# The second expert layer's first token lists are built inside the decay attention loop

**Profile.** One profiled execution on the slowest core, in us unless ns is written; L12 is line 12 of the kernel. 1 busy time (PEld: TensorE's weight loads), 2 busy tenths in 40 slices (PEclk: granted clock), 3 DMA queues, 4 the chain that ended last, 5 costly groups with the idle time before them and its releaser, 6 DMA issues. The chain is left out here.

```text
span 1065.4 us, 27416 instructions
## 1 busy us (share of the span) xinstructions
PE 971.5 (91%) x10446; PEld 661.7 (62%) x10446; DVE 765.0 (72%) x1604; ACT 730.6 (69%) x1473; POOL 439.4 (41%) x582
## 2 busy tenths in 40 slices
PE   5989999999999998985999988999999999689994
PEld 3333333333333333465999976787878888589994
DVE  6699999999999999768733545666666676673343
ACT  4658888888888888743566657676777777455653
POOL 3653221122222111152577533555555553147762
PEclk9889999999999999998999999999999999889997
DMA  2134111111111110071113312121214221021132
GB/s 76 62 113 134 54 31 32 33 33 40 42 42 32 32 32 2 3 237 32 58 51 109 98 50 105 41 81 41 81 42 159 101 100 42 11 60 51 54 95 87
DMA packets 42151, 68.68 MB, mean 64 GB/s; under 512 B 10088, under 2 KB 21096, under 8 KB 40104
## 3 DMA queue, kind: packets, MB, share of 16 engines
q1 hardware_dynamic: 34424, 55.12, 16.1%
q0 software_dynamic: 4992, 10.23, 3.5%
q10 hardware_dynamic: 2608, 1.58, 0.5%
HBM read 51.79 MB, written 14.68 MB: 62 GB/s over the span
## 5 line engine op out<-in xcount | busy, mean ns | idle before, releaser
L807 ACT ACTIVATE PB<-S 128x512 f32<-128x512 f32 x576 | 307.9, 597 | 71.5 <-PE S L613 66.6
L934 DVE TENSOR_REDUCE mx<-S 128x2 f32<-128x1024 f32 (+1 forms) x192 | 207.6, 1127 | 7.6 <-PE S L599 7.6
L875 POOL TENSOR_SCALAR_AFFINE_SELECT PB<-PB 128x512 f32<-128x512 f32 x128 | 79.0, 636 | 304.3 <-ACT PB L807 304.3
L648 PE MATMUL PV<-PB,VP 128*32 128x256 f32 (+2 forms) x2432 | 177.7, 379 | 0.5 <-POOL PB L875 0.5
L1708 DVE TENSOR_TENSOR m_hs<-m_gs,m_UP 128x512 f32<-128x512 f32 x78 | 53.6, 687 | 116.4 <-ACT m_gs L1578 113.0
L613 PE MATMUL S<-W 50*128 50x512 bf16 (+3 forms) x768 | 124.1, 328 | 5.0 <-ACT PB L807 4.2
L599 PE MATMUL S<-W 48*128 48x512 bf16 (+3 forms) x640 | 94.3, 326 | 12.9 <-DVE mx L930 4.9
L1445 POOL DMA_INDIRECT yd_rows<-m_ys,m_target x78 | 76.8, 985 | 57.6 <-DVE m_ys L1715 46.3
L1439 POOL DMA_INDIRECT m_xs<-xn_rows,m_source x78 | 75.7, 971 | 56.5 <-DVE m_source L1264 31.8
L648 PEld LDWEIGHTS PV<-PB,VP 128*32 128x32 f32 x2432 | 51.6, 108 | 69.7 <-issue 60.2
L599 PEld LDWEIGHTS S<-W 48*128 48x128 bf16 x640 | 26.8, 94 | 107.7 <-issue 45.1
(11 more groups left out here) (386 smaller groups left out, 1885.2 us busy)
## 6 DMA issues: line engine op xcount, KB each, us to landing
d_LQ<-l_rows SPq DMA_DIRECT2D x15, 1024.0 KB, 4.8
W<-qk_parts SPq DMA_DIRECT2D x210, 32.0 KB
qk_parts<-OT SPq DMA_DIRECT2D x24, 256.0 KB, 3.0
W<-qk_parts SPq DMA_DIRECT2D x30, 96.0 KB
W<-in_L_ffn_w_gate SPq DMA_DIRECT2D x1, 2048.0 KB, 9.4
W<-in_L_ffn_w_up SPq DMA_DIRECT2D x1, 2048.0 KB, 14.5
xn_rows<-m_XN SPq DMA_DIRECT2D x8, 256.0 KB, 2.3
m_GA<-yd_rows SPq DMA_DIRECT2D x8, 256.0 KB, 3.8
```

The costliest lines, as they stand in the source:

```text
L648: ins = nc.tensor.matmul(PV[32 * u:32 * u + 32, shift + col:shift + end], VP[:, g, kb, u // 2, :], PB[:, slot, col:end], start=(kb == 0 an ...
L807: nc.scalar.activation(PB[:, j % NPB, :], S2[:, j % 3, :], ACT.Exp, scale=SC).then_inc(exp_done, 1)
L875: nc.gpsimd.affine_select(out=tri, in_=tri, compare_op=ALU.is_ge, fill=0.0, base=0, pattern=[[0, U], [1, P]], channel_multiplier=-1).then_ ...
L934: nc.vector.reduce_max(mx[:, g % 2, c, :, heads[0], qb], S1[:, b, :, 0:w], AX.X)\
```

**Timings so far.**

| what | value |
|---|---|
| time, median of 3 runs | 1068.81 us |
| time of the profiled execution | 1067.18 us |
| its span | 1065.4 us |
| PE (TensorE) busy | 971.5 us, 91% |
| DVE (VectorE) busy | 765.0 us, 72% |
| ACT (ScalarE) busy | 730.6 us, 69% |
| POOL (GpSimd) busy | 439.4 us, 41% |
| mean granted clock of TensorE | 0.971 |
| PE busy in 905 to 922 us (last step) | 13.78 of 17 us, granted clock 0.90 |
| PE busy in 922 to 940 us (between the layers) | 9.06 of 18 us, granted clock 0.72 |

**Task.**

```python
x = x + diff_attention(layernorm(x))     # 16 heads, causal softmax twice
x = x + ffn(layernorm(x))                # expert layer, first time
x = x + decay_attention(layernorm(x))    # 16 heads of 64, chunked scan with decay
x = x + ffn(layernorm(x))                # expert layer, second time

def ffn(x):                              # 2048 tokens, 8 experts, 128 -> 512 -> 128
    scores = softmax(x @ router_w.T)
    w, ids = top_k(scores, 2); w = w / w.sum(-1)
    out = 0
    for e in range(8):
        h = silu(x @ w_gate[e]) * (x @ w_up[e])
        out += weight_of(e, w, ids) * (h @ w_down[e])
    return out
```

**Patch.** The first round of lists of the second expert layer moves into steps 9 to 15 of the decay loop: the counts' products into step 9, VectorE's operations in pieces behind the choice of experts of each step, the list products into step 13. The normalised rows of the first 8 tiles are written by ScalarE in steps 13 and 14, with a reciprocal square root that VectorE guesses from the bits and GpSimd refines in step 10, and are stored in step 14. GpSimd issues the eight gathers in step 15. The tables of the lists lie in the part of the expert weights' buffer that is unused in the loop, so only the two halves of weights that were overwritten (1 MB each; before, four were loaded in steps 10 to 13) are loaded, in step 15. In the expert layer these parts are skipped if `ready` is given, and 2 unread transposes stand where 24 stood.

```diff
 def decay_attention(...)
+                def first_counted():
+                    pe.wait_ge(best_d, FIRST_MARKED)
+                    first_counts(nc, COUNTS, route).then_inc(counted, 1)
+
+                def first_listed():
+                    pe.wait_ge(ready["placed"], 2)
+                    for n, k in enumerate((1, 0)):
+                        last = list_products(nc, SOURCES, ready["place"], ready["marks"], k, n == 0, n == 1)
+                    last.then_inc(ready["iv_done"], 1)
+
                 def project_out(t, half_updates):
                     pe.wait_ge(yt_copied, t * 2 + 2)
                     pe.wait_ge(supd_done, half_updates)
+                    if t == CPS:
+                        first_counted()
+                    elif t == NT - 4:
+                        first_listed()
...
 SyncE
-                    if t in (10, 11, 12, 13):
-                        front["load_again"](sp, t - 10)
...
+                    if t == NT - 2:
+                        sp.wait_ge(early_rows, CPS)
+                        sp.dma_start(ready["rows_out"], ready["rows"]).then_inc(rows_stored, 16)
+                    elif t == NT - 1:
+                        sp.wait_ge(lists_read, 1)
+                        for k in range(2):
+                            front["load_again"](sp, k)
...
 ScalarE, step
                         exp_decay(t, b, 1)
+                    if t in (CPS + 5, CPS + 6):
+                        rows_of_sequence(4 * (t - CPS - 5), 4 * (t - CPS - 4))
...
 GpSimd, step
                         state_decayed(t, 1)
+                    if t == CPS + 2:
+                        roots(0, 1)
                     mask(t, 2)
+                    if last:
+                        gathers(0, ready["early"] // 2)
                     if t < NT - 2:
                         keys_decayed(t + 1, 1 - b)
+                    if t == CPS + 2:
+                        roots(1, 3)
                     mask(t, 3)
...
                         mask(t + 1, 0)
+                    else:
+                        gathers(ready["early"] // 2, ready["early"])
...
 VectorE, add_out
+                    if t == CPS:
+                        dve.wait_ge(counted, 1)
+                        places.link(nc.vector.tensor_copy(tmp["ranks"], COUNTS))
+                    elif t == NT - 4:
+                        dve.wait_ge(ready["iv_done"], 1)
+                        places.link(nc.vector.tensor_copy(lists["iv"][:, :, 0:ready["slots"]], ...))
...
+                def lists_inside(t):
+                    if t == CPS + 1:
+                        guess()
+                    elif t == CPS + 2:
+                        tiles_of_experts(nc, places, lists, tmp, tmp["ranks"])
+                        first_bounds(nc, places, lists)
+                    elif t == CPS + 3:
+                        ranks_placed(...); rows_placed(...); slots_and_lanes(nc, places, tmp)
+                    elif t == CPS + 4:
+                        dve.wait_ge(root_step, 12)
+                        nc.vector.scalar_tensor_tensor(out=tmp["shift"], ...).then_inc(moved, 1)
+                        marks(1)
+                        lanes(1)
+                    elif t == CPS + 5:
+                        marks(0)
+                        lanes(0)
+                    elif t == CPS + 6:
+                        make_sources(...)
+                        first_experts(...)
+                    elif t == CPS + 7:
+                        make_targets(...)
+                        nc.vector.tensor_copy(tmp["turn"], tmp["half"]).then_inc(lists_read, 1)
...
                         choose(t - 2)
+                    lists_inside(t)
                     combine(t, b, 2)
...
 def moe(..., ready=None, later_choice=False)
-                first_counts(nc, RCA, route).then_inc(rca_done, 1)
+                if ready is None:
+                    first_counts(nc, RCA, route).then_inc(rca_done, 1)
...
-                products(IVA, place_a, marks_a, 0)
-                for _ in range(24):
+                if ready is None:
+                    products(IVA, place_a, marks_a, 0)
+                for _ in range(24 if ready is None else 2):
                     nc.tensor.transpose(GP[:, 1, 0:P], ident[:], ident[:])
                 pe.wait_ge(experts_loaded, loads)
...
-            return EARLY if s < LISTED else min(EARLY + 1 + 2 * (s - LISTED), s + 9, SLOTS)
+            return EARLY if s < LISTED else min(s + 9, SLOTS)
```

More of the change, by code:

```diff
@@ L15 @@
 LAMBDA_INIT = 0.8 - 0.6 * math.exp(-0.3 * (2 - 1))
+ROOT_GUESS = float(0x5F3759DF)
 LN_EPS = 1e-5
@@ L1135, in list_tables @@
     lists["counts"] = alloc("counts", [P, 2, E])
-    lists["sover"] = alloc("sover", [1, SLOTS, 3 * E])
     lists["etab"] = alloc("etab", [1, SLOTS], U32)
@@ L1188, in list_products, with tiles_of_experts @@
     return last
-def first_bounds(nc, chain, lists, tmp, RC):
+def tiles_of_experts(nc, chain, lists, tmp, RC):
     E, HT = Router.E, Router.NT // 2
     n = RC[:, HT * E:(HT + 1) * E]
-    over, counts, parts, ends = tmp["over"], lists["counts"], lists["parts"], lists["ends"]
+    over, counts, parts = tmp["over"], lists["counts"], lists["parts"]
     chain.link(nc.vector.tensor_tensor(over[:], n.unsqueeze(2).to_broadcast([P, E, 2 * HT]),
@@ L1201, in first_bounds @@
     chain.link(nc.vector.tensor_scalar(lists["full"][:], counts[:, 0], float(P), None, ALU.mult))
+def first_bounds(nc, chain, lists):
+    E = Router.E
+    counts, parts, ends = lists["counts"], lists["parts"], lists["ends"]
     chain.link(nc.vector.tensor_tensor_scan(out=ends[:], data0=lists["ones_f"][:], data1=parts[:], initial=0.0,
@@ L1222, in second_bounds, with ranks_placed, rows_placed @@
     chain.link(nc.vector.tensor_tensor(lists["jump"][:], ends[:, 0:E], lists["past"][:], ALU.subtract))
-def positions(nc, chain, lists, tmp, RC, base, bound, OH):
+def ranks_placed(nc, chain, tmp, RC, base, bound):
     E, HT = Router.E, Router.NT // 2
     ranks = RC[:, 0:HT * E].rearrange("p (t e) -> p t e", e=E)
-    pos, beyond, sel = tmp["pos"], tmp["beyond"], tmp["sel"]
     def wide(a):
         return a.unsqueeze(1).to_broadcast([P, HT, E])
-    chain.link(nc.vector.tensor_tensor(beyond[:], ranks, wide(bound), ALU.is_ge))
-    nc.vector.scalar_tensor_tensor(out=pos[:], in0=wide(base), scalar=float(P), in1=ranks, op0=ALU.mult, op1=ALU.add)
-    chain.link(nc.vector.tensor_tensor(beyond[:], beyond[:], wide(lists["jump"][:]), ALU.mult))
+    chain.link(nc.vector.tensor_tensor(tmp["beyond"][:], ranks, wide(bound), ALU.is_ge))
+    nc.vector.scalar_tensor_tensor(out=tmp["pos"][:], in0=wide(base), scalar=float(P), in1=ranks, op0=ALU.mult, op1=ALU.add)
+def rows_placed(nc, chain, lists, tmp, OH):
+    E, HT = Router.E, Router.NT // 2
+    pos, beyond, sel = tmp["pos"], tmp["beyond"], tmp["sel"]
+    jump = lists["jump"][:].unsqueeze(1).to_broadcast([P, HT, E])
+    chain.link(nc.vector.tensor_tensor(beyond[:], beyond[:], jump, ALU.mult))
     chain.link(nc.vector.scalar_tensor_tensor(out=pos[:], in0=beyond[:], scalar=float(P), in1=pos[:], op0=ALU.mult, op1=ALU.add))
@@ L1240, in positions, with slots_and_lanes @@
         chain.link(nc.vector.reduce_sum(tmp["posi"][:], sel[:].rearrange("p k t e -> p (k t) e"), AX.X))
+def slots_and_lanes(nc, chain, tmp):
     nc.vector.tensor_scalar(tmp["sloti"][:], tmp["posi"][:], 7, None, ALU.logical_shift_right)
@@ L1244, in positions, with mark_slots @@
     chain.link(nc.vector.tensor_copy(tmp["placeb"][:].rearrange("p k t -> p (k t)"), tmp["placei"][:]))
-def mark_places(nc, chain, tmp, marks, place_oh, slot_no, lane_no, tile_no, iop, k, placed):
+def positions(nc, chain, lists, tmp, RC, base, bound, OH):
+    ranks_placed(nc, chain, tmp, RC, base, bound)
+    rows_placed(nc, chain, lists, tmp, OH)
+    slots_and_lanes(nc, chain, tmp)
+def mark_slots(nc, chain, tmp, marks, slot_no, tile_no, iop, k):
     shape = [P, 8, marks.shape[4]]
@@ L1253, in mark_places, with mark_lanes @@
     nc.vector.tensor_tensor(tile, where, tile_no.unsqueeze(2).to_broadcast(shape), ALU.mult)
-    nc.vector.tensor_scalar(lane, where, iop, None, ALU.mult)
+    return nc.vector.tensor_scalar(lane, where, iop, None, ALU.mult)
+def mark_lanes(nc, tmp, place_oh, lane_no, k, placed):
     nc.vector.tensor_tensor(place_oh[:, k], lane_no, tmp["placeb"][:, k].unsqueeze(1).to_broadcast([P, P, 8]), ALU.is_equal)\
       .then_inc(placed, 1)
+def mark_places(nc, chain, tmp, marks, place_oh, slot_no, lane_no, tile_no, iop, k, placed):
+    mark_slots(nc, chain, tmp, marks, slot_no, tile_no, iop, k)
+    mark_lanes(nc, tmp, place_oh, lane_no, k, placed)
 def make_sources(nc, chain, lists, token, lo, hi, sourced):
@@ L1277, in make_targets, with first_experts, whole_tiles_behind, other_experts @@
                                    op0=ALU.add, op1=ALU.add).then_inc(targeted, 1)
-def first_experts(nc, chain, lists, sef, early, etab_ready):
-    E, SLOTS = Router.E, Router.SLOTS
[L1283 to L1286, removed]
```

(192 more changed lines are left out.)

13 lines of the change are left out of this document (7 added, 6 removed).

**Estimate beforehand.** The chain of waits ahead of the second expert layer's first product was taken as the bound on its start. 9.9 - 2.3 - 0.5 - 2.0 = 5.1 us gained, so 1063.7 us, 8 times in 10 between 1061.0 and 1067.0.

**Effect.** New time over old: 0.9925, so faster.

| | before | after |
|---|---|---|
| median time | 1068.56 us (4 runs, 1066.21 to 1069.07) | 1060.96 us (4 runs, 1060.41 to 1061.28) |
| ratio to before, 95% interval | | 0.9925 [0.9908, 0.9943] |
| profiled execution, its span | 1067.18 us, 1065.4 us | 1061.28 us, 1059.4 us |

The medians differ by 7.6 us, and the ratio makes the change 0.75% faster.

A forecast was written before the change was run, and what follows sets the result against it.

The forecast's parts named there:

- The main cause: Start of the second expert layer: moving lists, row store and gather into the decay loop gains 9.9 us on the path.
- The price in the decay loop: Decay loop, bound by TensorE: count products, list products and the wait for the choice's marks cost about 2.3 us together.
- the rival that they push the loop in full: Decay loop: VectorE's pieces, some 9 us, find no slack, giving 1072.7 us; chance of slower 0.06.
- The last step's gathers: Last decay step: four gathers on GpSimd, 1.0 us each, may delay the last mask by 0.5 us.
- The clock: Second expert layer: with 22 unread transposes gone, the first expert products run at the 1.2 GHz level, costing 2.0 us.
- the forecast's 5.1: Whole kernel: net gain in us, 9.9 at the layer's start less 2.3, 0.5 and 2.0.

**Why the prediction was right in direction and too small.**

**The main cause was named rightly.** Before, the second expert layer's first product stood 13.04 us behind the layer's first instruction, since VectorE's chain of list operations, the list products and the row gather came in between. With these moved into the decay loop it stands 2.99 us behind it: 10.05 us off the path, where the forecast had 9.9. With the lists in the loop but the gathers put back behind the layer's start, the distance is 4.45 us and the kernel takes 1061.53 us beside 1059.06 for the full change: the lists are the larger part (8.6 us), the gather 1.46 us of it.

**The step that failed: the changed limit on issued gathers was not priced.** The forecast's sum had no term for the line that lets GpSimd gather up to nine slots ahead from the start, though it serves both expert layers. In the first layer TensorE had waited 1.46 us for a gathered slot, because the limit let one gather through, then a scatter of results, and only then the next. With the new limit it takes 34.93 us instead of 37.00 from the first slot's products to the thirteenth's. The kernel before with this one line changed took 1064.65 us beside 1068.75 (ratio 0.9966, interval 0.9948 to 0.9984), and in its trace that stretch is 34.94 us; with the old limit put back into the changed kernel's first layer it is 36.60. That is 2.1 us of the gain; added to the forecast it would have given 1061.6 us.

**The price in the decay loop was set too high.** Forecast were 2.3 us for the products of the counts and lists and the wait ahead of them; the loop from the output products of tile 7 to those of tile 13 grew from 103.06 to 104.77 us, by 1.71, the same within 0.01 in four traces with the lists inside. The wait for the marks of the choice and the count products cost 1.41 us in step 9, and the list products 1.0 in step 13. But a few instructions later TensorE had waited 0.3 us for VectorE anyway, and that idle time took back 0.4 us each time. VectorE's list operations, up to about 2 us in a step, cost at most 0.1 us in steps 10 to 12: the rival that they push the loop in full, to 1072.7 us, is out.

**The last step's gathers cost nothing.** Forecast were 0.5 us for a late mask; from the output products of tile 13 to those of tile 14 it is 13.50 us with them and 13.50 without, in traces whose clock stayed up there. The four gathers ahead of the last mask end at 919.05 us and the mask starts at 919.14, 3.96 us later than before, as everything else there.

**The clock was right in kind.** With 22 unread transposes gone, the first expert products run at the 1.2 GHz level (granted clock 0.50 in 930 to 936 us, 1.00 in 937 to 950): eight take 2.05 us, the next slot's 1.13. From the first product to the sixth slot's the layer takes 16.39 and 16.69 us in two traces instead of 14.85, a price of 1.5 and 1.8 us where the forecast had 2.0. The Trainium skill, "TensorE: Matmul & The Clock Gate", Part 1, says that "the default state is throttled, and activity releases the throttle". These products agree, being slow behind an idle stretch (3.50 us until the layer's first instruction) and fast from the next slot on or the one behind it.

**The sum.** 10.05 at the layer's start, less 1.71 in the loop and 1.54 for the clock, is 6.8 us, and 2.07 in the first expert layer makes 8.9. Of the 3.8 us that the forecast's 5.1 was short of this, 2.1 is the limit; the prices of the loop, the last step and the clock, each put too high by about half a microsecond, make most of the rest. One trace of the changed kernel had 1.4 us more, because the output products of tile 14, in the last step, ran at full clock (2.02 us, 3.07 before) and so did the transposes ahead of them; in a second trace of the same kernel they took 3.53 us. The measured medians differ by 7.6 us in one set of runs and by 9.7 us in another. Single traces scatter by more than the 2.1 us between these: the attention stage ahead of all this takes 502.66 to 507.24 us in six traces, though the change does nothing there. That this moves the medians is likely, but not shown.

Open is whether the change makes the drop of the clock in the last step rarer: it stands in both traces with the lists behind the loop and in one of four with the lists inside. Not tried was a shorter run of unread transposes.

**What to carry to other kernels.**

Work that stands between two stages on an engine's small operations can be hidden in the stage ahead even if that one is full on another engine: look for the idle stretch just before the place where a piece goes in, and for the slack behind it. Price every line of a diff at every place that runs it; a limit in a helper that two layers share here also changed the layer that the change was not meant for. When the difference is under 1%, align the traces at instructions that both have, since a stage that the change leaves alone can differ by more between two executions.

**What the runs showed of the hardware that was not expected.**

The attention stage, with the same instructions in all six traces, took 502.66, 502.70, 503.82, 504.50, 505.09 and 507.24 us to the first expert product. Its stretch from 30 to 130 us shows a granted clock of 0.90 in the kernel before (first line) and 0.86 in the slowest trace (second line); it is 0.90 in the other three of the four shortest and 0.88 in that of 505.09 us:

```profile
30.00:130.00 100.00, 90.26 (x803) 34.83 (x803) 87.47 (x101) 70.11 (x134) 45.36 (x55) 0.90 0.31 93
...
30.00:130.00 100.00, 90.48 (x749) 34.31 (x747) 84.61 (x98) 67.29 (x129) 44.70 (x54) 0.86 0.29 89
```

In the last decay step the clock fell to 1.2 GHz in three of the six traces (granted clock 0.66 over 916 to 921 us in the kernel before). Of two traces of one and the same kernel, the changed one, one has it and the other has not (output products of 3.53 and 2.02 us), and TensorE's waits just ahead are the same in both, 0.99, 0.66 and 0.36 us.
